# Split parts for the last product f = G q of a graph kernel

## The diff under test

The operands of f become split parts, and f is made of three passes (high by high, high by low, low by high) with the helper `product`. ACT makes the high parts of q and g, POOL the low parts. In the step of its use, q's high part stands in ACT's order behind `scale_adj` and ahead of `relu_h`; q's low part stands in POOL's order behind the inverse root `rstd1` and ahead of `sum_squares`. The parts of g are made in the step in which g is made, two steps ahead of f. TensorE waits for the low parts.

```diff
+        q_split = [sb(f"q_{part}", [P, 2, D], fp32r) for part in ("high", "low")]
+        g_split = [sb(f"g_{part}", [P, 4, 2, P], fp32r) for part in ("high", "low")]
...
+            def low_q(i, c):
+
+                pool.wait_ge(s_q_hi, nth(i, c))
+                low_part(q_split[LOW][:, :], q_sb[:, :], q_split[HIGH][:, :], s_q_lo)
+
+            def low_g(i, c):
+
+                pool.wait_ge(s_g_hi, nth(i, c))
+                low_part(g_split[LOW][:, c % 4], g_sb[:, c % 4], g_split[HIGH][:, c % 4], s_g_lo)
...
                     inverse_root(i, c, rstd1[:, :], veps1, s_veps1, s_rstd1)
                 if is_step(i, c, 0):
                     pick(0, 2)
+                if live(i, c - 2):
+                    low_q(i, c - 2)
                 if live(i, c - 1) and not is_last(i, c - 1):
                     sum_squares(nc.gpsimd, pool, i, c - 1)
...
+                if live(i, c):
+                    low_g(i, c)
...
+            def high_q(i, c):
+
+                act.wait_ge(s_q, nth(i, c, 2, 1))
+                nc.scalar.activation(q_split[HIGH][:, :], q_sb[:, :], ACT.Copy).then_inc(s_q_hi, 1)
+
+            def high_g(i, c):
+
+                act.wait_ge(s_g, nth(i, c))
+                if later(i, c, 4):
+                    act.wait_ge(s_f_ps, nth(i, c - 4, 2, 1))
+                nc.scalar.activation(g_split[HIGH][:, c % 4], g_sb[:, c % 4], ACT.Copy).then_inc(s_g_hi, 1)
...
                     copy_x_t(i, c + 1)
                     scale_adj(i, c + 1)
+                if live(i, c - 2):
+                    if later(i, c, 3):
+                        act.wait_ge(s_f_ps, nth(i, c - 3, 2, 1))
+                    high_q(i, c - 2)
                 if live(i, c - 1):
                     relu_h(i, c - 1, 0)
...
                 if live(i, c):
+                    high_g(i, c)
                     act.wait_ge(s_u_ps, nth(i, c))
...
             def scale_q(i, c):
 
+                if later(i, c, 1):
+                    dve.wait_ge(s_q_lo, nth(i, c - 1))
...
                     for g in range(2):
-                        pe.wait_ge(s_q, nth(i, c - 2, 2, g))
+                        pe.wait_ge(s_q_lo, nth(i, c - 2))
+                        pe.wait_ge(s_g_lo, nth(i, c - 2))
                         pe.wait_ge(s_pre1, nth(i, c, 2, g))
-                        mm(ps_f[g], g_sb[:, (c - 2) % 4, g, :], q_sb[:, g, :], start=True, stop=True).then_inc(s_f_ps, 1)
+                        product(ps_f[g], 1, lambda a, k: g_split[a][:, (c - 2) % 4, g, :],
+                                lambda b, k: q_split[b][:, g, :]).then_inc(s_f_ps, 1)
```

More of the change, by code:

```diff
@@ L223, in gnn_hypergraph_kernel @@
         s_q = sem("q_ready")
+        s_q_hi = sem("q_high_ready")
+        s_q_lo = sem("q_low_ready")
+        s_g_hi = sem("g_high_ready")
+        s_g_lo = sem("g_low_ready")
         s_f_ps = sem("f_in_psum")
@@ L616, in scale_g @@
                     dve.wait_ge(s_f_ps, nth(i, c - 4, 2, 1))
+                    dve.wait_ge(s_g_lo, nth(i, c - 4))
                 nc.vector.tensor_tensor(g_sb[:, c % 4], ps_g.rearrange("p (g e) -> p g e", g=2), dn_wide[:, c % 2],
```

## What the kernel has to compute

```python
# layer 1
agg = adj @ x / max(sum(adj, -1), 1e-6)
x1  = layernorm(x + relu(concat([x, agg], -1) @ W.T))
# layer 2: H = (adj != 0), w = first row of adj
conv(v, W, b) = Dn[:, None] * (H @ (Be[:, None] * (H.T @ (v @ W.T)))) + b
        # Dn = 1 / (H @ w), Be = 1 / H.sum(0)
h   = layer_norm(relu(conv(x1, W1, b1))) * gamma + beta
out = layernorm(x1 + conv(h, W2, b2) + x1)
```

## Where the time went without the edit

| what | value |
|---|---|
| median of 3 runs | 450.29 us (447.45 to 450.61) |
| time of the profiled execution | 453.79 us |
| its span | 451.0 us |
| mean granted TensorE clock | 0.989 |
| TensorE matmuls (PE) busy | 427.3 us, 95% |
| weight loads (PEld) busy | 396.3 us, 88% |
| VectorE (DVE) busy | 374.7 us, 83% |
| ScalarE (ACT) busy | 288.5 us, 64% |
| GpSimd (POOL) busy | 232.7 us, 52% |
| share of PE in the chain that ended last | 84% |

### Its profile

The page is one execution under the profiler, slowest core; times in us unless marked ns, Lnnn a source line. Parts: engine busy times, 40 slices in busy tenths (PEclk is TensorE's granted clock), DMA queues, the critical chain, the costliest instruction groups (busy, mean ns, idle before and its releaser), DMA issues.

```text
span 451.0 us, 10190 instructions
## 1 busy us (share of the span) xinstructions
PE 427.3 (95%) x3053; PEld 396.3 (88%) x3053; DVE 374.7 (83%) x1229; ACT 288.5 (64%) x686; POOL 232.7 (52%) x334
## 2 busy tenths in 40 slices
PE   4889989799999999999999999999999999999992
PEld 3679889699999999999999999999999999999991
DVE  2677868779889988899889888898898879988775
ACT  2656556466766676767666777766666766766572
POOL 2136525644456655654456556555557555445541
PEclk9999989989999999999999999999999999999998
DMA  5312442642232254233223342222233333341102
GB/s 157 111 49 59 34 76 44 73 60 60 64 89 71 72 78 81 50 82 67 74 71 76 71 82 58 69 77 70 70 76 70 80 50 73 80 63 40 36 24 71
DMA packets 49069, 31.09 MB, mean 69 GB/s; under 512 B 11277, under 2 KB 48537, under 8 KB 49049
## 3 DMA queue, kind: packets, MB, share of 16 engines
q1 hardware_dynamic: 48224, 29.80, 31.9%
q10 hardware_dynamic: 824, 1.05, 0.8%
HBM read 22.42 MB, written 8.42 MB: 68 GB/s over the span
## 4 chain that ended last, share of the span: by engine, by line
PE 84%; DMA 6%; DVE 3%; SPq 3%; issue 2%; ACT 1%; POOL 0%; POOLq 0%; DVEq 0%
PE bank L893 42%; PE bank L983 20%; PE bank L903 6%; PE bank L964 5%; DMA x_sb<-in_x_dram 4%; PE bank L867 3%; PE bank L991 3%; PE bank L925 3%; DMA hub_sb<-in_adj_dram 2%; SPq L305 2%; PE bank L883 1%; PE bank L886 1%; PE bank L837 0%; SPq L302 0%; DVE q_sb L655 0%
## 5 line engine op out<-in xcount | busy, mean ns | idle before, releaser
L370 POOL TENSOR_TENSOR rstd<-veps,minus_half 128x2 f32<-128x2 f32 x64 | 48.3, 754 | 120.2 <-DVE veps L639 120.2
L456 ACT ACTIVATE h<-bank,vec_cols 128x256 f32<-128x256 f32 x128 | 53.8, 471 | 49.9 <-PE bank L893 49.9
L290 POOL TENSOR_TENSOR h_sq<-h_sq 128x256 f32<-128x256 f32 x62 | 47.3, 784 | 46.8 <-ACT h_sq L464 32.6
L983 PE MATMUL bank<-w2c_high,h_high 128*128 128x258 f32 x256 | 68.3, 293 | 0.2 <-ACT h_high L460 0.2
L983 PE MATMUL bank<-w2c_low,h_high 128*128 128x258 f32 x256 | 65.3, 282 | 0.0
L644 DVE TENSOR_TENSOR h_low<-h,h_high 128x512 fp32r<-128x512 f32 x64 | 44.8, 700 | 15.1 <-ACT h_high L460 12.7
L503 ACT ACTIVATE yb_high<-bank 128x256 fp32r<-128x256 f32 x64 | 24.3, 383 | 45.1 <-PE bank L893 45.1
L893 PE MATMUL bank<-u_t_high,w1t_high 128*128 128x256 f32 x256 | 51.8, 284 | 0.0
L893 PE MATMUL bank<-u_t_low,w1t_high 128*128 128x256 f32 x256 | 51.6, 283 | 0.0
L893 PE MATMUL bank<-u_t_high,w1t_low 128*128 128x256 f32 x256 | 51.5, 283 | 0.0
L983 PEld LDWEIGHTS bank<-w2c_high,h_high 128*128 128x128 f32 x256 | 48.7, 190 | 0.5 <-DVE q_sb L655 0.4
(11 more groups left out here) (105 smaller groups left out, 1122.0 us busy)
## 6 DMA issues: line engine op xcount, KB each, us to landing
x_sb<-in_x_dram SPq DMA_DIRECT2D x32, 256.0 KB
out_dram<-out_sb SPq DMA_DIRECT2D x32, 256.0 KB
adj_sb<-in_adj_dram SPq DMA_DIRECT2D x32, 128.0 KB
hub_sb<-in_adj_dram SPq DMA_DIRECT2D x64, 64.0 KB
dn_wide<-dn_rows SPq DMA_DIRECT2D x30, 128.0 KB, 4.2
w_raw<-in_L_gnn_W_dram ACTq DMA_DIRECT2D x2, 512.0 KB, 8.0
w_raw<-in_L_gnn_W_dram SPq DMA_DIRECT2D x1, 512.0 KB, 4.2
dn_rows<-dn SPq DMA_DIRECT2D x30, 1.0 KB
```

Source lines behind the costliest of these rows:

```text
L290: ops.tensor_tensor(h_sq2[:, b], h_sq[:, 2 * b], h_sq[:, 2 * b + 1], ALU.add).then_inc(s_h_sq2, 1)
L370: nc.gpsimd.tensor_tensor(rstd, veps[:, :], minus_half[:, :], ALU.pow).then_inc(s_rstd, 1)
L456: nc.scalar.activation(h[:, m], z_banks(i, c)[b][:, (m % 2) * 2 * P:(m % 2 + 1) * 2 * P], ACT.Relu, bias=b1_col[:, m:m + 1]).then_inc(s_h, 1)
L983: mm(ps_q[g][:, 0:D + 2], h_split[part][:, m, g, :], w2c[other][:, m, :], start=((part, m, other) == (HIGH, 0, HIGH)), stop=((part, m) == ...
```

## On the chip

Slower: a run takes 21.1% more time than it did.

| | kernel before | changed kernel |
|---|---|---|
| median | 449.95 us (447.45 to 450.61, 4 runs) | 544.6 us (542.94 to 546.5, 4 runs) |
| ratio, 95% interval | | 1.2109 [1.2071, 1.2148] |
| span of the profiled execution | 451.0 us | 542.1 us |
| mean granted TensorE clock | 0.989 | 0.925 |

The change makes the kernel 21% slower. The profile page of the changed kernel begins so; of its fourth part (the chain that ended last, shares of the span by engine and by line) the first line is shown.

What follows compares the result with a forecast made beforehand. TensorE was taken to bound the kernel: 2.2 us of wait less 0.16 saved is about 2.0 a step, 60 over 30 pairs; drain and load waits about cancel, so 450 becomes about 510 us, range 500 to 540.

Steps and rivals of the forecast that it cites:

- The wait: Ahead of f in every steady step, TensorE waits about 2.2 us for q's low part, made by GpSimd behind rstd1.
- The cheaper product: On TensorE, f's six split-part matmuls take 0.71 us instead of 0.87, saving 0.16 us a step, some 5 over 30 pairs.
- The clock: Upside risk on TensorE: if each wait lowered the granted clock, another 1 to 1.7 us a step would follow.
- The drain: At the kernel's end, after the 30 pairs, the change adds perhaps 2 us.
- The load waits at the start: Waits for loads at the kernel's start absorb about as much as the drain adds, perhaps 2 us.
- GpSimd's idle time would take the work in without harm: The added work on GpSimd fits into its idle 1.62 us, which helps GpSimd and not TensorE.

## Looking back

### Why the prediction missed

The main cause of the slowdown: TensorE, which sets the time, waits in every step for q's low part, because GpSimd makes it behind the inverse root rstd1, at the moment at which f is due. The waits come to 63.6 us in the changed kernel's trace, and the idle time brings TensorE's clock down for the matmuls behind it, some 28 us more. With nothing but the subtraction moved ahead of rstd1 the kernel took 465.95 us, 2.9% above the kernel before instead of 21.1%.

Point by point, the forecast being 510 us in a range of 500 to 540, and the time 544.6:

- *The wait* was forecast at 2.2 us a step and recurring in every step. This held. In 22 of the 30 steps ahead of the drain TensorE stands idle for 2.0 us ahead of f, in six for 2.7; in one followed closely f starts at 257.65 instead of 255.47. The order of events came as read: rstd1 for 0.69 us, the subtraction (forecast 1.43 us, measured 1.40 in the mean), then f within 0.05 us.
- *The cheaper product* was put at 0.71 us instead of 0.87. Behind the wait it takes 0.81 (257.65 to 258.46), since the first matmul after idle time is followed only after 0.22 us; with the wait removed it took the 0.71 us forecast (225.44 to 226.15). That is 3 us less saved over 30 steps.
- *The clock* is the step that failed. It was named as a risk, at 1 to 1.7 us a step if each wait brought it down, and left out of the sum. In fact a fall costs 1.5 us (a step of 16.40 against one of 14.86), and of the 29 steps from one start of f to the next 19 took 16.3 us or more, and 8 about 14.9: 19 times 1.5 is 28 us, most of the 35 by which the forecast fell short. With the wait filled by 16 matmuls whose product is thrown away, the mean clock was 0.989 again and the kernel took 516.86 us, close to the 510 that the sum without the clock had given. The kernel before already showed that a pause costs clock: after a stretch in which TensorE was busy 1.87 of 4 us, the clock stood at 0.65 for the next 4. A pause of 2 us in every step should have been priced at that rate in the likeliest case, and the upper end of the range set above all steps falling.
- *The drain* was put at 2 us. From the start of the last f ahead of it to the end, the kernel before took 22.6 us (428.37 to 451.0) and the changed one 28.9 (513.16 to 542.1): 6.3 us more, and the last product alone waits 4.9 us for q's low part.
- *The load waits at the start* were said to absorb about 2 us. They absorbed more: two early steps of the kernel before, lengthened by waits for x, took 16.8 and 17.8 us instead of 12.73, 9.2 us more in all, and the changed kernel has no such step. Its first f starts 2.6 us later (50.33 against 47.73), which leaves 6.6.
- *GpSimd's idle time would take the work in without harm*: this was wrong for VectorE, though it moved the time little here. The norm of x1 went from 409 to 866 ns. A step at full clock is explained without it: the 12.72 us of the kernel before, the 2.2 by which f starts late, and nearly 0.1 less for the product, come to the measured 14.86 within 0.05. So it lay under TensorE's wait. With the parts made but the product plain and free of that wait, the norm took 869 ns and the kernel 487.04 us, 7.4% above the kernel before; with two powers of tiny operands in the subtraction's place as well, the norm took 407 ns and the kernel 465.77 us, 2.5% above.

The Trainium skill, "TensorE: Matmul & The Clock Gate", section "What's actually happening", says that the array's clock has two levels, 1.2 and 2.4 GHz, and that the gate follows how busy the engine has been. The traces agree: matmuls of 258 columns start 0.12 us apart in a stretch with the clock at 1.00 and 0.21 behind a wait, with the clock at 0.55, and with the idle time filled the fall is gone.

The Trainium skill, "SBUF — State Buffer", section "Who interferes with whom", says that VectorE and GpSimd share a pair of ports, held for a whole instruction, in which a VectorE operation with two operands in that memory, among others, can be blocked by a GpSimd operation that reads it. The traces agree: the low part of h, with two such operands, stretches from 0.69 to 1.22 us beside GpSimd's sums of squares (257.99 in the changed kernel), while the low part of x_t, with one operand in PSUM, keeps its 0.69 us beside the subtraction for q's low part (224.34 in the run with the subtraction moved).

### What to carry to other kernels

A cheaper product on the engine that sets the time is worth nothing, as here, if its operands pass through another engine's queue at the moment of use; look at where the new instruction stands in that queue and what it stands behind, and put it into the gap ahead. A pause of the matmul engine can cost more than its length (here 1.5 us more in 19 of 29 steps): price the lower clock behind it in the main sum, not as a risk. And an idle engine was no free place for work here: with the subtraction on GpSimd, VectorE's norm took 866 ns instead of 409.

### What the runs showed of the hardware that was not expected

- A pause of about 2.0 us in a step of 15 to 16 us was followed by a granted clock of 0.55 for 3.74 us in one step and by 1.00 throughout in another (226.39 to 241.25). What decides between the two was not tried.
- Added work made the kernel faster: 480 matmuls, 62.4 us busy, gave back 28 us.
- Beside GpSimd's subtractions VectorE's tiny operations were stretched most in proportion: with q's low part made ahead of rstd1, var_h, 128x2 numbers, took 447 ns in the mean where it took 176 before; with two powers in place of that subtraction, mean_sq took 564 where it took 159.
